# Unread matmuls in the slots of a recurrence and in front of the shared experts

## The chip, the core and the metric

The kernel runs on one core of a Trainium2 chip. Its engines are TensorE (PE, matrix products into PSUM), VectorE (DVE), ScalarE (ACT), GpSimd (POOL) and SyncE (SP, which issues DMAs). The engines run their own instruction streams and wait for each other by semaphores. TensorE's clock is granted by a throttle at one of two levels, 1.2 or 2.4 GHz; the profile calls it PEclk, 0.50 or 1.00. The metric is the device time of one execution in microseconds.

## The reference

A pre-norm decoder layer over x, 16 sequences of 256 tokens with 256 features, in float32, three blocks each with a residual:

```python
x = x + attention(layernorm(x))            # Fourier-domain attention
x = x + recurrent(layernorm(x), ctx, ctx)  # below
x = x + moe(layernorm(x))                  # 8 experts, top 2, and shared experts

def step(carry, xs):                       # 256 times, one token of all 16 sequences
    r = decay * r + kt * vt
    inp = (qt * r) @ Wi.T + bi
    gate = sigmoid(inp @ Wg.T + bg)
    blended = gate * state + (1 - gate) * inp
    state = tanh(blended @ A.T + inp @ Bm.T)
    out = state @ Wo.T + bo
# moe: softmax scores of 8 experts, the best two, a capacity per expert,
# silu(x We_gate) * (x We_up) We_down by expert, and the same form for the shared experts
```

Only `state` runs from step to step. Everything else of the recurrence can be computed for many tokens at once.

## The kernel before, in words

`build` calls three functions one after the other: `attention`, `recurrence` and `ffn`. Each of them has a block of instruction streams, one for each engine, and all engines meet at the end of a block.

`recurrence` cuts the 256 steps into 16 spans (`NS`) of 16 steps (`T`). Each engine runs `program(turn, eng)`, which calls `turn(n, q)` for n from -3 (`-LEAD`) to 17 (`NS + BEHIND - 1`); turns 4 to 11 are a hardware loop, the others are written out, and only in those is `n` a Python integer. A turn has 16 slots t. In slot t of turn n, each engine does step t of span n if there is a span n (`here(n)`), and then a fixed share of the work of the spans around it. The order in each slot is written out by hand in each engine's `turn`.

The step is a loop over three engines. DVE makes `blend_hi` and `blend_lo` from the gate and the state (L879 to L882), PE multiplies them by the three f16 parts of A into the PSUM bank `acc` (L1090, 12 and 4 products of 16 columns), and ACT takes the tanh into `state` (L981), for which DVE waits.

The share of the other spans on PE, in slots of turn n: the output product of span n-1 (`project`, L1009 and its bias L1011, slots 0 to 3), the router scores of span n-2 (`score`, L1080, slots 4 to 7), the input product of span n+2 (`input_sums`, L1033, slots 4 to 7) into `in_i`, its gate product (`gate_sums`, L1055, slots 10 to 12), the sums that go into `acc` of span n+1 (`sum_inputs`, L1020, slots 0, 2, 8, 9, 11, 12, 14, and `sum_rest`, L1026, slots 8, 9, 13, 15), and transposes (`turn_in`, L1064, slots 13 and 14 of n+3; `turn_out`, L1072, slots 14 and 15 of n-1). DVE's `project` adds the output product to the residual (L848), statistics and normalising follow (L853 to L868, the power on POOL), then `turn_out`, ACT's copy `turned` (L940), the scores, and their copy to `logits` (L872). In turns near the ends the spans that don't exist fall away, and their slots carry less.

`keep_warm(n)` issues n products of `wxo_t` with itself into the bank `out_y`, whose result nobody reads. Before the change they stand at three places of the lead-in.

`ffn` starts with the routing (a chain of small operations on DVE, L1469 to L1505) beside the shared experts (`gate_up`, L1208, then `tanh` L1243, `gated` L1254 and L1256, `hidden_low` L1261, `down` L1223). `x_high` and `x_low` split the tokens into two parts first (L1230, L1235). Then come the routed experts (L1611 to L1643).

Of the kernel before, what the change touches and what calls it, by code (L numbers as in the profile page):

```python
# [7 lines left out]
P = 128  # L8
B, S, E = 16, 256, 256
# [5 lines left out]
F32 = mybir.dt.float32  # L15
# [69 lines left out]
T = SB * TT  # L85
# [599 lines left out]
def recurrence(nc, sb_, sem_, bank, resid, sums_all, tok3, logits, x2, mhalf, w, cols, ws_parts, ident, ones3, bias_parts):  # L685


    ctx = ExitStack()
    LEAD, BEHIND, AHEAD = 3, 2, 5
    NS, W = B, SB * P  # L690
    with ctx:
# [27 lines left out]
        in_t, in_i, in_z, out_y, out_t, out_l = bank[0], bank[1], bank[2], bank[5], bank[6], bank[7]  # L719
# [15 lines left out]
        def here(n):  # L735

            return not isinstance(n, int) or 0 <= n < NS
# [28 lines left out]
        with nc.Block() as block:  # L766
# [235 lines left out]
            def _(pe):  # L1002
# [34 lines left out]
                def take_high(i, q, n):  # L1037
                    if n == 0:
                        pe.wait_ge(inp_ready, i * 4 + 4)
                    nc.tensor.matmul(in_i[:, n * W:(n + 1) * W], minus[:, :], inp_hi[q][:, n, :], start=False, stop=True, skip_group_check=True).then_inc(inp_taken, 1)  # L1040
# [43 lines left out]
                def step(n, q, t):  # L1084
                    for ready, operand, count in ((hi_ready, blend_hi, 3), (lo_ready, blend_lo, 1)):
                        pe.wait_ge(ready, n * T + (t + 1))
                        for m in range(KB):
                            for i in range(count):
                                for k in range(KB):
                                    last = nc.tensor.matmul(acc[q][:, m, t, :], a_part[i][:, k, m * P:(m + 1) * P], operand[:, k, :], start=False, stop=False, skip_group_check=True)  # L1090
                    last.then_inc(stepped, 1)

                def keep_warm(n):

                    for _ in range(n):
                        nc.tensor.matmul(out_y[:, 0:E], w["wxo_t"][:, 0, 0:P], w["wxo_t"][:, 0, :], start=True, stop=True)

                warm_up = {(-LEAD, 13): 16, (1 - LEAD, 4): 2, (1 - LEAD, 10): 2}
                inputs_in = {0: (0,), 2: (1,), 8: (2, 3), 9: (4, 5), 11: (6, 7), 12: (8, 9), 14: (10, 11)}
                rest_in = {8: 0, 9: 1, 13: 2, 15: 3}  # L1100

                def turn(n, q):
                    if isinstance(n, int) and n == -1:
                        pe.wait_ge(cast, 9)
                    for t in range(T):
                        if isinstance(n, int):
                            keep_warm(warm_up.get((n, t), 0))
                        if here(n):
                            step(n, q, t)
                        if t < 4 and here(n - 1):  # L1110
                            project(n - 1, 1 - q, t // 2, t % 2)
                        if 4 <= t < 8 and here(n - 2):
                            score(n - 2, (t - 4) // 2, t % 2)
                        if 4 <= t < 8 and here(n + 2):
                            input_sums(n + 2, (t - 4) // 2, t % 2)
                        if 10 <= t < 13 and here(n + 2):
                            gate_sums(n + 2, q, t - 10)
                        if t == 10 and here(n + 2):
                            for half in range(KB):
                                take_high(n + 2, q, half)  # L1120
                        if here(n + 1):
                            for c in inputs_in.get(t, ()):
                                sum_inputs(n + 1, 1 - q, c)
                            if t in rest_in:
                                sum_rest(n + 1, 1 - q, rest_in[t])
                        if t in (13, 14) and here(n + 3):
                            turn_in(n + 3, t - 13)
                        if t in (14, 15) and here(n - 1):
                            turn_out(n - 1, t - 14)
                program(turn, pe)  # L1130


def ffn(nc, a, sb, sem, bank, resid, rows_all, xt_all, logits, out, w, ws_parts, ident, dispatched, tok3):

    ctx = ExitStack()
    with ctx:
        slot = [sb(f"slot_rank{k}", [P, NT], U32, ctx) for k in range(2)]
        shared = shared_experts(nc, lambda name, shape, dt=F32: sb(name, shape, dt, ctx), lambda name: sem(name, ctx), bank, resid, xt_all, ws_parts)
        experts = expert_weights(nc, a, lambda name, shape, dt=F32: sb(name, shape, dt, ctx), lambda name: sem(name, ctx), w)
        routing = route_and_share(nc, a, lambda name, shape, dt=F32: sb(name, shape, dt, ctx), lambda name: sem(name, ctx), bank, rows_all, logits, slot, dispatched, resid, out, w, shared, experts)  # L1140
        routed = routed_experts(nc, lambda name, shape, dt=F32: sb(name, shape, dt, ctx), lambda name: sem(name, ctx), bank, ident, dispatched, out, experts, tok3, shared, routing)
        with nc.Block() as block:
            @block.sync
            def _(sp):
                routing.sync(sp)
                for i in range(0, B - 4, 2):
                    routing.store(sp, i)
                routed.sync(sp)

            @block.scalar  # L1150
            def _(act):
                routing.scalar(act)
                routed.scalar(act)

            @block.tensor
            def _(pe):
                routing.tensor(pe)
                routed.tensor(pe)

            @block.gpsimd  # L1160
            def _(pool):
                routing.gpsimd(pool)
                routed.gpsimd(pool)

            @block.vector
            def _(dve):
                routing.vector(dve)
                routed.vector(dve)
# [176 lines left out]
    return experts  # L1345


def route_and_share(nc, a, sb, sem, bank, rows_all, logits, slot, dispatched, resid, out, w, shared, experts):

    spare = [w[name][:, k, :] for name in ("wi_t", "wg_t", "a_t", "bm_t", "wxo_t") for k in range(KB)]  # L1350

# [61 lines left out]
        shared.act_turn(act, B - 1, 1, last=True)  # L1413

    def tensor(pe):
        for h in range(2):
            shared.gate_up(pe, 0, 0, h, True)
        for h in range(2):
            shared.gate_up(pe, 1, 1, h, False)
        pe.wait_ge(masks_ready, 1)  # L1420
        pe.wait_ge(step, COUNTS_READY)
        for m, rows in enumerate((total_bf, upto, picked)):
            last = nc.tensor.matmul(bank[0][:, 0:NT * NEXP], masks[:, m, :], rows[:, :], start=(m == 0), stop=(m == 2))
        last.then_inc(counted, 1)
        shared.down(pe, 0, 0, True)
        with pe.Fori(1, B // 2) as pair:
            for q in range(2):
                shared.pe_turn(pe, pair * 2 + q, q)
# [88 lines left out]
    routing = Stages()  # L1517
# [274 lines left out]
```

## Time and profile before

| | us |
|---|---|
| median of 3 timed runs | 957.89 |
| lowest, highest | 955.03, 958.03 |
| the profiled execution | 959.92 |
| its span | 958.0 |
| PE busy | 883.3 (92%) |
| DVE busy | 632.1 (66%) |
| ACT busy | 424.2 (44%) |
| POOL busy | 337.9 (35%) |
| mean granted clock | 0.952 |

The span runs from the first to the last instruction of one profiled execution. The attention ends at about 265 us of it, the recurrence runs from 266 to 604, the experts from there to the end. A busy TensorE is not one at its peak: its records overlap, and a product at 1.2 GHz counts as busy for longer than the same at 2.4.

### The profile page before, as it was taken

To read this page: it belongs to the slowest core of one execution; us is meant where nothing else is said; L and a number is where in the kernel's file an instruction comes from. 1 tells how busy PE (TensorE), PEld (TensorE's weight loads), DVE (VectorE), ACT (ScalarE), POOL (GpSimd) and SP (SyncE) were. 2 spreads that over 40 slices of the span, in tenths; PEclk is the share of its full clock that TensorE was granted. 3 is DMA by queue.
4 is the path that set the end of the run, shared out by engine and by line. 5 is a ranking of instruction groups with operands and counts; after the bars stand their busy time and mean duration, and the time that the engine had idled before them with its cause. 6 is when DMAs were issued, how large, how long until landed. Compare 5 with 4: busy or idle time off the path is not lost. (4 is left out here: it accounts for less than half of the span.)

```text
span 958.0 us, 25202 instructions
## 1 busy us (share of the span) xinstructions
PE 883.3 (92%) x9129; PEld 786.7 (82%) x9129; DVE 632.1 (66%) x1886; ACT 424.2 (44%) x1011; POOL 337.9 (35%) x352
## 2 busy tenths in 40 slices
PE   1769999999989999999999997789999999999994
PEld 1557777777767888888888876789999999999994
DVE  5537888877744677777777655676667566666662
ACT  2355656566333334444443422233333355555552
POOL 4114344443430001001100100057784056666675
PEclk8798999999997999999999986799999999999997
DMA  5399300000020000100010000223432577677544
GB/s 153 97 289 414 127 11 22 22 22 22 23 78 1 24 25 25 40 28 22 22 44 12 14 25 13 87 87 127 144 126 44 121 131 136 129 139 139 97 80 49
DMA packets 77965, 76.85 MB, mean 80 GB/s; under 512 B 20538, under 2 KB 74062, under 8 KB 76622
## 3 DMA queue, kind: packets, MB, share of 16 engines
q1 hardware_dynamic: 62692, 58.14, 20.4%
q0 software_dynamic: 14592, 17.33, 9.8%
q8 instruction: 40, 0.66, 0.3%
q10 hardware_dynamic: 618, 0.54, 0.2%
q14 instruction: 23, 0.19, 0.1%
HBM read 34.94 MB, written 38.93 MB: 77 GB/s over the span
## 5 line engine op out<-in xcount | busy, mean ns | idle before, releaser
L1590 POOL DMA_INDIRECT out<-tok,slot_beside x80 | 125.9, 1574 | 97.0 <-ACT tok L1691 54.1
L1090 PEld LDWEIGHTS bank<-blend_hi,a_part 128*128 128x128 f16 x3072 | 103.9, 97 | 43.9 <-DVE blend_hi L879 33.2
L981 ACT ACTIVATE state<-bank 128x32 f32<-128x32 f32 x256 | 50.5, 197 | 171.9 <-PE bank L1090 169.4
L1090 PE MATMUL bank<-blend_hi,a_part 128*128 128x16 f16 x3072 | 117.2, 170 | 8.0 <-DVE blend_hi L879 7.9
L879 DVE TENSOR_TENSOR blend_hi<-gate,state 128x32 f16<-128x32 f32 x256 | 49.2, 192 | 78.7 <-ACT state L981 77.0
L796 POOL TENSOR_SCALAR ve_in<-mv_in 128x2 f32<-128x2 f32 x16 | 3.5, 218 | 227.9 <-DVE mv_in L838 227.9
L1437 POOL DMA_INDIRECT dispatched<-tok,slot_rank x64 | 66.5, 1039 | 44.1 <-DVE slot_rank L1466 24.9
L1090 PE MATMUL bank<-blend_lo,a_part 128*128 128x16 f16 x1024 | 64.0, 171 | 0.0
L882 DVE TENSOR_TENSOR blend_lo<-blend,blend_hi 128x32 f16<-128x32 f32 x256 | 49.1, 192 | 8.9
L338 POOL TENSOR_TENSOR ctx_sq<-tok 128x512 f32 (+1 forms) x16 | 16.7, 1042 | 102.7 <-DVE sums_all L527 79.0
L603 PE MATMUL bank<-fwd,xn 128*128 128x256 f32 x128 | 34.1, 414 | 19.7 <-DVE xn L456 19.7
L1708 ACT ACTIVATE shared_hid_hi<-tok 128x512 fp32r<-128x512 f32 x40 | 25.3, 632 | 59.1 <-DVE tok L1740 59.1
L880 DVE TENSOR_TENSOR blend<-gate,state 128x32 f32<-128x32 f32 x256 | 47.3, 185 | 0.0
L1033 PE MATMUL bank<-ret,wi_t 128*128 128x256 f32 x128 | 45.7, 450 | 1.5 <-DVE ret L825 1.5
L1742 DVE TENSOR_TENSOR shared_hid_lo<-tok,shared_hid_hi 128x512 fp32r<-128x512 f32 x40 | 27.7, 693 | 28.0 <-ACT shared_hid_hi L1708 28.0
L603 PEld LDWEIGHTS bank<-fwd,xn 128*128 128x128 f32 x128 | 25.2, 207 | 25.1 <-DVE xn L456 10.9
L1249 ACT ACTIVATE shared_hid_hi<-shared_h 128x512 fp32r<-128x512 f32 x32 | 20.2, 632 | 57.3 <-DVE shared_h L1256 57.3
L1009 PE MATMUL bank<-wxo_t,state 128*128 128x256 f32 x128 | 45.6, 443 | 0.0
L1090 PEld LDWEIGHTS bank<-blend_lo,a_part 128*128 128x128 f16 x1024 | 43.7, 97 | 0.0
L1026 PE MATMUL bank<-rest,a_half 128*128 128x256 f32 x128 | 43.4, 422 | 0.0
L629 PE MATMUL bank<-wqk_hi,fxt_hi 128*128 128x512 f32 x64 | 25.8, 485 | 16.1 <-DVE bias_parts L493 16.1
L1738 DVE SCALAR_TENSOR_TENSOR tok<-tok,bank 128x512 f32<-128x512 f32 x40 | 27.5, 688 | 18.6 <-ACT tok L1704 18.6
(293 smaller groups left out, 2795.8 us busy)
## 6 DMA issues: line engine op xcount, KB each, us to landing
dispatched<-zeros SPq DMA_DIRECT2D x10, 1088.0 KB, 17.1
tok<-dispatched SPq DMA_DIRECT2D x40, 256.0 KB
resid<-in_x SPq DMA_DIRECT2D x16, 256.0 KB, 2.6
tok<-in_ctx_t SPq DMA_DIRECT2D x2, 2048.0 KB, 11.9
x_after_attention<-resid SPq DMA_DIRECT2D x16, 256.0 KB, 2.1
resid<-x_after_attention SPq DMA_DIRECT2D x16, 256.0 KB, 2.7
tok<-xf SPq DMA_DIRECT2D x16, 256.0 KB, 2.5
out<-resid SPq DMA_DIRECT2D x64, 64.0 KB
```

The source lines that it names most:

```text
L603: last = nc.tensor.matmul(bank[0][:, m * S:(m + 1) * S], xn[:, k, m * P:(m + 1) * P], fwd[:, k, :], start=(k == 0), stop=(k == SB - 1))
L879: nc.vector.tensor_tensor(blend_hi[:, :, :], gate[q][:, :, t, :], before, ALU.mult).then_inc(hi_ready, 1)
L880: nc.vector.tensor_tensor(blend[:, :, :], gate[q][:, :, t, :], before, ALU.mult).then_inc(blended, 1)
L882: nc.vector.tensor_tensor(blend_lo[:, :, :], blend[:, :, :], blend_hi[:, :, :], ALU.subtract).then_inc(lo_ready, 1)
L981: nc.scalar.activation(state[q][:, :, t, :], acc[q][:, :, t, :], ACT.Tanh, scale=1.0 / (A_UP * UP)).then_inc(tanh_done, 1)
L1009: nc.tensor.matmul(out, state[q][:, k, s * (T // SB):(s + 1) * (T // SB), :], w["wxo_t"][:, k, :], start=(k == 0), stop=False)
L1026: nc.tensor.matmul(acc[q][:, n].rearrange("p t b -> p (t b)"), a_half[:, k, n * P:(n + 1) * P], rest[q][:, k, :], start=False, stop=False, ...
L1033: last = nc.tensor.matmul(in_i[:, n * W:(n + 1) * W], w["wi_t"][:, k, n * P:(n + 1) * P], ret[:, k, :], start=(n == 0 and k == 0), stop=Fa ...
L1090: last = nc.tensor.matmul(acc[q][:, m, t, :], a_part[i][:, k, m * P:(m + 1) * P], operand[:, k, :], start=False, stop=False, skip_group_ch ...
L1437: nc.gpsimd.indirect_dma_start(out=dispatched, out_offset=bass.IndirectOffsetOnAxis(slot[k][:, n:n + 1], 0), in_=rows_all[:, n, :], in_off ...
L1590: nc.gpsimd.indirect_dma_start(out=rows_out, out_offset=bass.IndirectOffsetOnAxis(beside[:, j, k, 1:2].bitcast(U32), 0), in_=yo[j % ECH][: ...
L1742: nc.vector.tensor_tensor(flat(hid_lo[q][:, :, :]), tile, flat(hid_hi[q][:, :, :]), ALU.subtract).then_inc(hid_lo_ready, 1)
```

## The change

`keep_warm` gets the bank to write as an argument. In turns before 0 it stands where it stood, ahead of the slot's work, with three more in slot 4 of turn -1. In turn 0 one stands behind the step in slots 0 to 3, into `out_y`. In turn 14 (`NS - 2`) one stands behind the step in slots 4, 5, 6, 7 and 10, in turn 15 in slots 4 to 15, into `in_i`, whose spans have all been served by then. Turn 16 (`NS`) gets six in slot 8, turn 17 one in slot 0. Six products of `ident` with itself into bank 1 open TensorE's stream in `ffn`. No wait and no semaphore is added or removed, and no other engine's stream changes.

```diff
--- before.py
+++ after.py
@@ -1090,12 +1090,16 @@
                                     last = nc.tensor.matmul(acc[q][:, m, t, :], a_part[i][:, k, m * P:(m + 1) * P], operand[:, k, :], start=False, stop=False, skip_group_check=True)
                     last.then_inc(stepped, 1)
 
-                def keep_warm(n):
+                def keep_warm(n, into):
 
                     for _ in range(n):
-                        nc.tensor.matmul(out_y[:, 0:E], w["wxo_t"][:, 0, 0:P], w["wxo_t"][:, 0, :], start=True, stop=True)
-
-                warm_up = {(-LEAD, 13): 16, (1 - LEAD, 4): 2, (1 - LEAD, 10): 2}
+                        nc.tensor.matmul(into[:, 0:E], w["wxo_t"][:, 0, 0:P], w["wxo_t"][:, 0, :], start=True, stop=True)
+
+                warm_up = {(-LEAD, 13): 16, (1 - LEAD, 4): 2, (1 - LEAD, 10): 2, (-1, 4): 3}
+                warm_up.update({(0, t): 1 for t in range(4)})
+                warm_down = {(NS - 2, t): 1 for t in (4, 5, 6, 7, 10)}
+                warm_down.update({(NS - 1, t): 1 for t in range(4, T)})
+                warm_down.update({(NS, 8): 6, (NS + 1, 0): 1})
                 inputs_in = {0: (0,), 2: (1,), 8: (2, 3), 9: (4, 5), 11: (6, 7), 12: (8, 9), 14: (10, 11)}
                 rest_in = {8: 0, 9: 1, 13: 2, 15: 3}
 
@@ -1104,9 +1108,14 @@
                         pe.wait_ge(cast, 9)
                     for t in range(T):
                         if isinstance(n, int):
-                            keep_warm(warm_up.get((n, t), 0))
+                            if n < 0:
+                                keep_warm(warm_up.get((n, t), 0), out_y)
                         if here(n):
                             step(n, q, t)
+                        if isinstance(n, int):
+                            if n == 0:
+                                keep_warm(warm_up.get((n, t), 0), out_y)
+                            keep_warm(warm_down.get((n, t), 0), in_i)
                         if t < 4 and here(n - 1):
                             project(n - 1, 1 - q, t // 2, t % 2)
                         if 4 <= t < 8 and here(n - 2):
@@ -1137,7 +1146,7 @@
         slot = [sb(f"slot_rank{k}", [P, NT], U32, ctx) for k in range(2)]
         shared = shared_experts(nc, lambda name, shape, dt=F32: sb(name, shape, dt, ctx), lambda name: sem(name, ctx), bank, resid, xt_all, ws_parts)
         experts = expert_weights(nc, a, lambda name, shape, dt=F32: sb(name, shape, dt, ctx), lambda name: sem(name, ctx), w)
-        routing = route_and_share(nc, a, lambda name, shape, dt=F32: sb(name, shape, dt, ctx), lambda name: sem(name, ctx), bank, rows_all, logits, slot, dispatched, resid, out, w, shared, experts)
+        routing = route_and_share(nc, a, lambda name, shape, dt=F32: sb(name, shape, dt, ctx), lambda name: sem(name, ctx), bank, rows_all, logits, slot, dispatched, resid, out, w, ident, shared, experts)
         routed = routed_experts(nc, lambda name, shape, dt=F32: sb(name, shape, dt, ctx), lambda name: sem(name, ctx), bank, ident, dispatched, out, experts, tok3, shared, routing)
         with nc.Block() as block:
             @block.sync
@@ -1345,7 +1354,7 @@
     return experts
 
 
-def route_and_share(nc, a, sb, sem, bank, rows_all, logits, slot, dispatched, resid, out, w, shared, experts):
+def route_and_share(nc, a, sb, sem, bank, rows_all, logits, slot, dispatched, resid, out, w, ident, shared, experts):
 
     spare = [w[name][:, k, :] for name in ("wi_t", "wg_t", "a_t", "bm_t", "wxo_t") for k in range(KB)]
 
@@ -1413,6 +1422,8 @@
         shared.act_turn(act, B - 1, 1, last=True)
 
     def tensor(pe):
+        for _ in range(6):
+            nc.tensor.matmul(bank[1][:, 0:P], ident[:, :], ident[:, :], start=True, stop=True)
         for h in range(2):
             shared.gate_up(pe, 0, 0, h, True)
         for h in range(2):
```

## Rows read from the trace of the kernel before

**Rows 1.** The first line of the page: the span and its instructions.

```profile
span 958.0 us, 25202 instructions
```

**Rows 2.** Windows: stretch, length, busy time (count) by engine, PEclk, DMA share, GB/s.

```profile
293.60:296.90 3.30, 1.97 (x50) 1.59 (x51) 2.48 (x13) 0.91 (x4) 0.00 (x0) 1.00 0.00 0
297.00:307.00 10.00, 10.00 (x129) 7.62 (x127) 3.60 (x22) 2.77 (x11) 0.93 (x2) 0.50 0.01 2
337.00:341.00 4.00, 4.00 (x65) 3.37 (x65) 2.79 (x16) 0.79 (x4) 0.00 (x0) 1.00 0.01 4
567.30:570.00 2.70, 2.31 (x53) 1.91 (x53) 2.60 (x11) 0.39 (x2) 0.17 (x1) 1.00 0.00 0
583.70:597.20 13.50, 10.38 (x147) 8.18 (x147) 6.69 (x33) 3.18 (x11) 0.97 (x2) 0.50 0.07 22
597.40:600.70 3.30, 0.87 (x7) 0.66 (x8) 1.77 (x8) 0.00 (x0) 0.93 (x2) 1.00 0.00 0
600.80:610.90 10.10, 7.08 (x32) 6.61 (x31) 5.53 (x13) 2.65 (x5) 0.45 (x2) 0.50 0.51 154
627.70:630.10 2.40, 0.04 (x1) 0.00 (x0) 2.26 (x6) 0.00 (x0) 0.43 (x1) 1.00 0.00 0
631.50:634.80 3.30, 3.30 (x17) 3.30 (x17) 2.81 (x5) 0.61 (x2) 2.69 (x3) 0.50 0.30 109
```

**Rows 3.** Timeline of TensorE in the lead-in: start, duration, engine, line, operation, count, idle.

```profile
266.11 7.14 PE L1096 MATMUL bank<-wxo_t 128*128 128x256 f32 x32 [1.18 <-PEq L267]
...
275.25 1.99 PE L1033 MATMUL bank<-ret,wi_t 128*128 128x256 f32 x8
...
283.30 3.66 PE L1033 MATMUL bank<-ret,wi_t 128*128 128x256 f32 x8 [1.46 <-DVE ret L825]
```

**Rows 4.** Timeline of TensorE in spans 0 and 1: the first part of single slots.

```profile
296.86 0.48 PE L1090 MATMUL bank<-blend_hi,a_part 128*128 128x16 f16 x12 [0.52 <-DVE blend_hi L879]
...
307.87 0.46 PE L1090 MATMUL bank<-blend_hi,a_part 128*128 128x16 f16 x12
...
318.09 0.46 PE L1090 MATMUL bank<-blend_hi,a_part 128*128 128x16 f16 x12
...
322.49 0.46 PE L1090 MATMUL bank<-blend_hi,a_part 128*128 128x16 f16 x12
...
326.05 0.46 PE L1090 MATMUL bank<-blend_hi,a_part 128*128 128x16 f16 x12
```

**Rows 5.** Timeline of TensorE in spans 13 to 15: the first part of single slots.

```profile
539.74 0.46 PE L1090 MATMUL bank<-blend_hi,a_part 128*128 128x16 f16 x12
...
544.35 0.45 PE L1090 MATMUL bank<-blend_hi,a_part 128*128 128x16 f16 x12
...
558.18 0.46 PE L1090 MATMUL bank<-blend_hi,a_part 128*128 128x16 f16 x12
...
562.59 0.46 PE L1090 MATMUL bank<-blend_hi,a_part 128*128 128x16 f16 x12 [0.29 <-DVE blend_hi L879]
...
578.22 0.46 PE L1090 MATMUL bank<-blend_hi,a_part 128*128 128x16 f16 x12
...
583.73 0.49 PE L1090 MATMUL bank<-blend_hi,a_part 128*128 128x16 f16 x12 [0.29 <-DVE blend_hi L879]
...
591.57 0.49 PE L1090 MATMUL bank<-blend_hi,a_part 128*128 128x16 f16 x12
```

**Rows 6.** Timeline of TensorE and VectorE behind the last slot.

```profile
592.49 2.05 PE L1009 MATMUL bank<-wxo_t,state 128*128 128x256 f32 x4
...
596.70 0.76 DVE L848 TENSOR_TENSOR resid<-bank,resid 128x256 f32<-128x256 f32 x2 [4.86 <-PE bank L1011]
...
600.26 0.91 PE L1072 MATMUL bank<-ident,xf 128*128 128x128 f32 x4 [2.43 <-DVE xf L868]
...
603.77 0.17 DVE L872 COPY logits<-bank 128x16 f32<-128x16 f32 x1 [3.24 <-PE bank L1080]
...
612.10 0.69 DVE L1254 SCALAR_TENSOR_TENSOR shared_h<-shared_h,bank 128x512 f32<-128x512 f32 x1 [1.89 <-ACT shared_h L1243]
```

## The prediction

> **What bounds the kernel now.** I read the windows of the clock first, then the timeline of TensorE slot by slot, then the chain of waits at the end. The span is 958.0 us [rows 1]. TensorE leads almost everywhere, and what this change can touch is its clock, which has two levels: PEclk 1.00 is 2.4 GHz, 0.50 is 1.2 GHz. The reader should see in rows 2 that the low level does not follow idle time of any length. It comes behind stretches in which the slots of the recurrence carry little more than the sixteen 16-column matmuls of the step: 1.97 us busy of 3.30 (293.60:296.90), and then 0.50 for all of 297 to 307. Where each slot also carries a wide matmul the stretch is busy throughout and the clock stays at 1.00 (337:341) [rows 2]. The same happens in span 14 (2.31 busy of 2.70 at 567.30, with only pairs of short matmuls in slots 11 and 12), and behind slot 7 of span 15, where the clock is low from 583.70 to 597.20, and again from 600.80 to 610.90 [rows 2].
>
> Who sets the pace: a slot of the recurrence is a closed loop of DVE, PE, ACT. With nothing else in it, it lasts 1.10 us at the full clock, (562.59-558.18)/4, and 1.12 at the low one, (591.57-583.73)/7 [rows 5]. So a bare slot hardly feels the clock; a slot with wide matmuls does. After the routing TensorE works densely up to the routed experts' last tile, in the same order as before, so what is saved ahead of that arrives at the end in full.
>
> **The price of one filler.** A `keep_warm` matmul is 128x256 in f32 and leaves two records. Sixteen of them, 32 records, take 7.14 us: 0.44 each at full clock. At low clock eight records of the same shape take 3.66 against 1.99, so a filler costs 0.9 there [rows 3]. Slots 4 to 7 of span 1 carry exactly one such f32 product each and last (322.49-318.09)/4 = 1.10 us [rows 4]: a filler alone in a warm slot fits under the loop and is free. With the two small router products beside it a slot is like those of span 13: (544.35-539.74)/4 = 1.15 instead of 1.10 [rows 5]. That is +0.20 per four slots.
>
> **Lead-in.** Three fillers, 1.3 us, go into a 1.46 us wait for DVE's `ret` ahead of input_sums, which then ran at the low clock: 3.66 instead of 1.99 [rows 3]. The fillers fit in the wait. If the clock holds, ACT gets span 1's input sums 1.67 earlier; the six products that PE does between them and the gate products shorten less than ACT's way, which takes back 0.1. This lies on the path to slot 0, since the first blend stands behind span 1's tanh on DVE. **-1.5**, between 0 and -1.7.
>
> **Span 0.** Fillers in slots 0 to 3, which held nothing or one short product: free by the above. They give these slots what slots 0 to 3 of span 1 have. From slot 4 to slot 11 span 0 needs 307.87-296.86 = 11.01 us, span 1, warm and with the same work, 326.05-318.09 = 7.96 [rows 4]. **-3.0**.
>
> **Span 14 and the start of 15.** Fillers in slots 4 to 7 (+0.20) and 10 (free). From slot 8 of span 14 to slot 3 of span 15 there are 578.22-562.59 = 15.63 us for eleven slots [rows 5]. Warm, seven of them take 1.10, and four (8, 9, 15, and 0 behind it), with an f32 product and two short ones or two transposes, take about 1.16: 12.35. **-3.3, net -3.1.**
>
> **Span 15.** Fillers in slots 4 to 15. Slots 4 to 7 +0.20; slots 8 to 13 turn from 1.12 to 1.10, -0.1; behind slots 14 and 15 the filler stands with two transposes (0.44+0.22), +0.1, and the last of them stands before the output product: PE is now free 0.44+0.66 = 1.1 us after the last step starts, against 592.49-591.57 = 0.92 [rows 5, 6], +0.2. **Net +0.4.**
>
> **Behind the last slot.** From the start of the output product to DVE's sum 596.70-592.49 = 4.21 us at low clock [rows 6]. Eight f32 records at 0.22 and two bias products at 0.12 are 2.0, and 0.2 to DVE: **-2.0**. Then DVE, POOL and DVE need 600.26-596.70 = 3.56 us until the next transposes [rows 6]. Into this go span 14's scores (0.9) and six fillers (2.6), 3.5 together: covered with nothing to spare, so I allow **+0.05**. At the low clock they would last 6.9 and delay the transposes by 3.3. From transposes to logits 603.77-600.26 = 3.51 us; warm, the transposes need 0.6 instead of 0.91 and the scores 1.0 instead of 1.9: **-1.15**. The single filler between fits in ACT's copy.
>
> **In front of the shared experts.** Six f32 products with the identity, half as wide as a filler, 0.22 each, 1.3 in all, run while DVE makes the first x_lo (about 1.8 us): free. The first two blocks of 24 products then start warm. What this buys is not the 2.3 us that PE saves: DVE's chain takes over, which waited 1.89 us for the first block (612.10) [rows 6] and is busy without a gap from there until the routing is done. **-1.9.** Everything behind shifts with it.
>
> **An open term.** The low stretch at 631.50 comes after a wait of 2.4 us (627.70:630.10) [rows 2] that the change does not touch; it costs about 1.7 (24 products take 4.5 instead of 2.9). This one execution can't tell whether such a wait always brings a fall, so it may be gone or stay when all before it shifts, and a new one may come at the first wait for DVE: 0, bounds -1.7 and +1.7.
>
> **Sum.** 1.5+3.0+3.1-0.4+2.0-0.05+1.15+1.9 = 12.2 us. The profiled execution took 959.92, 1.9 more than its span [rows 1], which gives 947.7. The three timed runs have their median 2.0 lower, at 957.89, and one at 955.03; the difference is of the size of one or two low stretches, which would be the open term or the lead-in's. From the median it is 945.7. I take 946.0, nearer to the median since it is what is compared.
>
> **A rule that speaks against it.** In rows 2 the clock fell at 297 although no wait of TensorE ahead of it was longer than half a microsecond (0.52 before slot 4 [rows 4]). The Trainium skill, page "TensorE: Matmul & The Clock Gate", section "HAM oscillation — how this bites in real kernels", tells the loss as one of idle gaps between bursts: the clock falls when TensorE waits for long. By that rule span 0 and spans 14 and 15 would have nothing to gain from fillers, and only the tail's real waits would (rival c). The trace disagrees at 297.
>
> **Rivals.** (a) *The thin slots stay too thin.* Slots 11 to 13 of span 14 get no filler, and the clock fell behind just these (570). If it still falls there, the six slots to slot 2 of span 15 keep about 2.0 us, or the lead-in keeps its 1.5: 948. For it: 2.31 of 2.70 busy was not enough. Against: slots 8 to 10 ahead are full now.
> (b) *The tail hides it.* The last spans' output and the router are chains of DVE, POOL and ACT; if the six fillers overrun the 3.56 us by half a microsecond and DVE's routing chain, not the first block, sets 612.10, then 2 of the tail's 5 us are not seen: 948. Against: that row's idle is released by ACT's tanh, which waits for PE.
> (c) *Only long waits of TensorE bring the clock down*: then spans 0, 14 and 15 gain nothing. Left are lead-in, output, transposes, scores and experts, 1.5+2.0+1.15+1.9 = 6.5, less the fillers' 0.6 in slots 4 to 7 and behind: 952. Against: the fall at 297.
> (d) *Slower: the fillers don't hold the clock and are paid at the low price*, 0.9 each. A cold slot with one lasts about 1.4: 21 slots at +0.3 are 6.3; the six in the tail 3.3; the identity products 0.8; the lead-in's three 1.3. Sum +11.7: 969.6. It decides as soon as one f32 product per slot does not keep 1.00. Against: 337:341 and slots 4 to 7 of span 1 at the warm 1.10.
> (e) *It doesn't do what it says*: losses elsewhere, low stretches that only change their place, cancel it, 957.
>
> **Chances.** Forecast 0.66, (a) 0.14, (b) 0.10, (c) 0.04, (d) 0.04, (e) 0.02. A change of this kernel is told from none at 0.3%, 2.9 us. Faster: forecast, (a), (b), (c), 0.94; same 0.02; slower 0.04. The range, 943 to 950.5, takes the open term on both sides, (a) and (b), and leaves (c), (d), (e) out with their 0.1.
>
> **What would show it.** PEclk 1.00 from the lead-in to the shared experts without a break; slots 4 to 11 of span 0 in 8.0 us; slot 8 of span 14 to slot 3 of span 15 in 12.4; from the last step to the logits' copy about 9.3 us (603.77-591.57 = 12.2 now); no idle of DVE before the first gated product. 74 more records on TensorE (31 fillers and six identity products, two each). I am wrong if slots with a filler take over 1.2 us, if the transposes start more than 3.7 us after DVE's sum, or if the shifted routing chain brings a new low stretch while TensorE waits for DVE.

## The result

The changed kernel takes 948.9 us (median of 4 runs, 948.2 to 949.9) against 956.5 (4 runs, 955.0 to 958.0) for the one before: a ratio of 0.9917, with a 95% interval of 0.9901 to 0.9934. That is 7.6 us less. Three further comparisons, below, gave 7.7, 8.4 and 9.7. The forecast was 946.0, and its sum of 12.2 us was too large by 4.6. That the time is off by only 2.9 is in part luck: the forecast started from a median of 957.9 for the kernel before, 1.4 above the 956.5 measured beside the changed kernel, and so a base that was too high took back part of a gain that was too large.

From the page of the kernel after: span and instructions, busy time of TensorE, and its granted clock in 40 slices.

```profile
span 948.0 us, 25350 instructions
...
PE 885.1 (93%) x9203; PEld 788.2 (83%) x9203; DVE 632.0 (67%) x1886; ACT 424.2 (45%) x1011; POOL 337.9 (36%) x352
...
PEclk8898999999999999999999999999999999999997
```

The span is 10.0 us shorter than that of [rows 1], and the profiled execution took 949.92 against 959.92. So trace against trace the gain is 10.0, and the medians show 7.6: this difference is the first thing to explain.

The windows of the kernel after, columns as in [rows 2]:

```profile
291.50:307.00 15.50, 15.50 (x270) 12.34 (x269) 8.84 (x48) 5.46 (x21) 0.92 (x2) 1.00 0.01 2
554.00:565.40 11.40, 11.04 (x201) 9.26 (x200) 8.41 (x43) 3.35 (x13) 1.50 (x2) 1.00 0.01 2
565.60:568.90 3.30, 3.30 (x43) 2.89 (x40) 1.19 (x7) 0.39 (x2) 0.00 (x0) 0.50 0.26 83
569.00:596.00 27.00, 25.87 (x344) 20.20 (x341) 14.10 (x68) 7.96 (x25) 2.32 (x6) 1.00 0.06 21
596.30:599.50 3.20, 3.20 (x17) 3.17 (x16) 2.72 (x6) 0.86 (x2) 0.00 (x0) 0.50 0.47 115
599.70:617.70 18.00, 16.87 (x137) 16.16 (x136) 16.54 (x34) 4.99 (x9) 0.00 (x0) 1.00 0.23 78
617.80:620.10 2.30, 0.00 (x0) 0.00 (x0) 2.16 (x6) 0.00 (x0) 0.44 (x1) 1.00 0.00 0
620.20:623.50 3.30, 3.30 (x15) 3.30 (x16) 3.20 (x7) 1.56 (x3) 2.69 (x3) 0.50 0.20 74
623.60:630.00 6.40, 6.40 (x55) 6.40 (x55) 4.57 (x8) 2.27 (x4) 4.88 (x6) 1.00 0.25 92
```

The low stretch of span 0 (297 to 307 in [rows 2]) is gone, and so are the one that began in slot 8 of span 14 and the one in span 15. Three are left: 565.6 (slots 14 and 15 of span 14), 596.3 (in front of the shared experts) and 620.2, behind a wait of 2.3 us in which TensorE did nothing (617.8).

Single rows of TensorE and VectorE in the same trace, in order of time:

```profile
282.37 1.46 PE L1096 MATMUL bank<-wxo_t 128*128 128x256 f32 x6
...
284.01 1.99 PE L1033 MATMUL bank<-ret,wi_t 128*128 128x256 f32 x8 [0.18 <-DVE ret L825]
...
291.55 0.45 PE L1090 MATMUL bank<-blend_hi,a_part 128*128 128x16 f16 x12
...
291.95 0.68 PE L1096 MATMUL bank<-wxo_t 128*128 128x256 f32 x2
...
292.61 0.46 PE L1090 MATMUL bank<-blend_hi,a_part 128*128 128x16 f16 x12
...
566.67 0.51 PE L1090 MATMUL bank<-blend_hi,a_part 128*128 128x16 f16 x12
...
567.15 1.20 PE L1026 MATMUL bank<-rest,a_half 128*128 128x256 f32 x2
...
568.57 0.51 PE L1090 MATMUL bank<-blend_hi,a_part 128*128 128x16 f16 x12
...
586.37 1.03 PE L1009 MATMUL bank<-wxo_t,state 128*128 128x256 f32 x4
...
588.52 0.76 DVE L848 TENSOR_TENSOR resid<-bank,resid 128x256 f32<-128x256 f32 x2 [3.09 <-PE bank L1011]
...
592.08 0.76 PE L1072 MATMUL bank<-ident,xf 128*128 128x128 f32 x4
...
594.62 0.17 DVE L872 COPY logits<-bank 128x16 f32<-128x16 f32 x1 [2.28 <-PE bank L1080]
...
602.10 0.69 DVE L1263 SCALAR_TENSOR_TENSOR shared_h<-shared_h,bank 128x512 f32<-128x512 f32 x1 [0.58 <-ACT shared_h L1252]
```

The three fillers (six records, 282.37) fill the wait for `ret` down to a rest of 0.18, and input_sums takes 1.99 instead of 3.66 [rows 3]. A slot with a filler and a short product lasts 292.61-291.55 = 1.06 us. At 567.15 two f32 records take 1.20: here the clock is low, and the slot lasts 568.57-566.67 = 1.90. The first gated product (602.10) still waits 0.58 for ACT, against 1.89 before [rows 6].

Where the time went, worked out from the timelines of six traces (narrow and all_filled are experiments, below). All marks are starts: of ACT's tanh of a slot, or of the row named. The last row holds the wait of 2.4 us for DVE; the change has nothing in it.

| us | before, 1st trace | before, 2nd | after, 1st | after, 3rd | narrow | all_filled |
|---|---|---|---|---|---|---|
| start to input_sums(0) | 275.25 | 274.85 | 275.94 | 275.91 | 275.31 | 275.86 |
| to slot 0 of span 0 | 17.83 | 16.17 | 16.19 | 16.17 | 16.17 | 16.20 |
| slots 0 to 4, span 0 | 4.42 | 4.41 | 4.41 | 4.41 | 4.75 | 4.40 |
| slots 4 to 11, span 0 | 10.97 | 9.77 | 7.92 | 7.92 | 10.32 | 7.94 |
| span 1 to slot 0 of 14 | 240.09 | 239.94 | 240.03 | 239.99 | 239.95 | 240.06 |
| slots 4 to 8, span 14 | 4.40 | 4.42 | 4.41 | 4.40 | 4.71 | 4.40 |
| slot 8 of 14 to slot 3 of 15 | 15.64 | 15.43 | 13.44 | 12.36 | 15.50 | 12.50 |
| slots 3 to 15, span 15 | 13.36 | 13.37 | 13.24 | 13.26 | 15.64 | 13.25 |
| last step to DVE's sum | 4.49 | 4.41 | 2.70 | 2.70 | 5.22 | 2.70 |
| sum to logits copy | 7.07 | 7.26 | 6.10 | 6.11 | 6.10 | 6.10 |
| logits to first gated product | 8.33 | 7.86 | 7.48 | 6.68 | 7.47 | 6.78 |
| first to second `down` | 12.67 | 12.88 | 12.88 | 11.41 | 11.41 | 11.41 |

From before's first trace to the first of after the rows give 1.64+3.05+2.20+0.12+1.79+0.97+0.85 = 10.6 less, and 0.69+0.21 more (the attention's end and the last row); the spans say 10.0.

### The profile page after: what moved, and what is told of

Read it like the earlier page. It is cut to its first block and busy times, and to the rows that moved or that the text cites. A ratio compares the mean times of both kernels' runs of the same rounds, so it can differ in the third digit from the quotient of the medians.

```text
span 948.0 us, 25350 instructions
## 1 busy us (share of the span) xinstructions
PE 885.1 (93%) x9203; PEld 788.2 (83%) x9203; DVE 632.0 (67%) x1886; ACT 424.2 (45%) x1011; POOL 337.9 (36%) x352
## 5 line engine op out<-in xcount | busy, mean ns | idle before, releaser
L603 PEld LDWEIGHTS bank<-fwd,xn 128*128 128x128 f32 x128 | 25.2, 208 | 26.8 <-DVE xn L456 12.5
L1009 PE MATMUL bank<-wxo_t,state 128*128 128x256 f32 x128 | 42.8, 419 | 0.0
L1033 PE MATMUL bank<-ret,wi_t 128*128 128x256 f32 x128 | 41.9, 417 | 0.2 <-DVE ret L825 0.2
L1026 PE MATMUL bank<-rest,a_half 128*128 128x256 f32 x128 | 41.1, 402 | 0.0
```

Of the source, the lines that this page charges most:

```text
L603: last = nc.tensor.matmul(bank[0][:, m * S:(m + 1) * S], xn[:, k, m * P:(m + 1) * P], fwd[:, k, :], start=(k == 0), stop=(k == SB - 1))
L1009: nc.tensor.matmul(out, state[q][:, k, s * (T // SB):(s + 1) * (T // SB), :], w["wxo_t"][:, k, :], start=(k == 0), stop=False)
```

## The experiments

**before_again: the kernel before, a second trace.** No edit.

> The kernel before, once more, for a second trace. Theory P (the low stretches of the clock do not fall at the same places in every execution): the time is 955 to 958, and this trace differs from the first by one or two low stretches, 1.1 to 1.7 us each, so that the first trace (959.92) overstated what fillers can give back. Rival Q (the low stretches are the same in every execution): the same seven low stretches stand at the same places within 0.5 us, and the 3 us between the timed runs come from elsewhere, such as DMA in the attention.

Measured: 956.51 us (10 runs, 953.8 to 961.1), ratio 1.0002 (0.9983 to 1.0022); the other runs of before beside it went from 953.6 to 959.1 (24 runs). The span of this trace is 954.6, 3.4 us below the first. Its windows:

```profile
281.40:284.00 2.60, 1.13 (x6) 0.99 (x6) 2.36 (x8) 0.96 (x2) 0.00 (x0) 1.00 0.21 72
284.00:295.70 11.70, 9.86 (x125) 8.26 (x123) 5.26 (x24) 4.75 (x14) 0.93 (x2) 1.00 0.01 1
295.90:302.60 6.70, 6.70 (x90) 5.10 (x89) 2.38 (x16) 1.54 (x6) 0.42 (x2) 0.50 0.01 2
558.70:572.20 13.50, 12.80 (x170) 10.58 (x169) 7.15 (x38) 2.48 (x11) 0.92 (x2) 0.50 0.07 22
579.20:592.70 13.50, 10.32 (x159) 8.03 (x157) 6.87 (x34) 3.38 (x12) 0.97 (x2) 0.50 0.07 22
596.30:606.30 10.00, 6.71 (x29) 6.18 (x30) 5.64 (x14) 2.65 (x5) 0.45 (x2) 0.50 0.43 128
627.00:630.20 3.20, 3.20 (x17) 3.20 (x16) 3.13 (x6) 0.81 (x2) 2.47 (x2) 0.50 0.24 87
```

The lead-in has no low stretch here, span 0 has 6.8 us of it instead of 10.2, and spans 14 and 15 have one piece of 13.6 and one of 13.7. The row of input_sums in this trace:

```profile
282.91 1.99 PE L1033 MATMUL bank<-ret,wi_t 128*128 128x256 f32 x8 [1.47 <-DVE ret L825]
```

The wait ahead of it is 1.47 us, as long as in the first trace (1.46 [rows 3]), and the products took 1.99 instead of 3.66. The same program with the same wait brings the clock down in one execution and not in the other. Theory P holds: the places differ by execution. The first trace was at the slow end: of the 34 runs of this kernel here, one took longer than its 959.92. Of the 12.2 us that I read from it, the lead-in's (1.66) and part of span 0's (1.20) are not there in this second execution. But this trace is at the light end as well. p_start, p_spans and p_tail, below, each leave parts of the kernel as they were before, and their traces count for those parts: the lead-in falls in two of four executions (17.83 and 17.85, against 16.17 and 16.17), and span 0 takes 11.0 in three of four.

**p_start: only the fillers of lead-in and span 0.**

```diff
-                warm_down = {(NS - 2, t): 1 for t in (4, 5, 6, 7, 10)}
-                warm_down.update({(NS - 1, t): 1 for t in range(4, T)})
-                warm_down.update({(NS, 8): 6, (NS + 1, 0): 1})
+                warm_down = {}
...
-        for _ in range(6):
-            nc.tensor.matmul(bank[1][:, 0:P], ident[:, :], ident[:, :], start=True, stop=True)
```

> Only the fillers of the lead-in (three) and of span 0 (four). Theory: slots 4 to 11 of span 0 take 8.0 us instead of 11.0 and the lead-in gives up to 1.6, so 3.0 to 4.6 us less than before. Rival (the parts don't add up): under 2 us.

Measured: 953.98 us (10 runs), ratio 0.9973 (0.9961 to 0.9985), 2.6 us less. In its trace slots 4 to 11 of span 0 take 7.94, as expected, the rest is as before. The median is below the expected 3.0 to 4.6 and above the rival's 2; the interval, 1.4 to 3.7 us, excludes neither. The traces give 2.7 for span 0 (10.97, 9.77, 10.98 and 10.95 without the fillers) and 0.8 for the lead-in on average, 3.5 in all.

**p_spans: only the fillers of spans 14 and 15.** The edit takes out `(-1, 4): 3`, the line of `(0, t)`, the line of `(NS, 8)` and the six identity products.

> Only the fillers of spans 14 and 15. Theory: slot 8 of span 14 to slot 3 of span 15 in 12.4 to 13.4 us instead of 15.6, and then nothing in span 15, but the output product starts warm: 2.0 more. In all 2.5 to 4.5 us less than before. Rival (the tail's fillers are needed too): under 1.5 us.

Measured: 952.16 us (5 runs), ratio 0.9944 (0.9923 to 0.9965), 4.4 us less (3.3 to 7.4). Slot 8 of span 14 to slot 3 of span 15 takes 13.24, and the way from the last step to DVE's sum 2.70: the output product runs warm because the slots ahead of it kept the clock, not because of the fillers behind it. The expectation held, at its upper end.

**p_tail: only the fillers behind the last slot and the six identity products.** The edit takes out the lead-in's three new fillers and those of spans 0, 14 and 15.

> Only the fillers behind the last slot and the six identity products in front of the shared experts. Theory: the clock is low when the last slot ends, the output product stays slow (4.2 us), the six fillers run partly at the low clock and overrun DVE's 3.6 us, the shared experts' first block gains up to 1.9: between 1 us slower and 2 us faster than before. Rival (each part is worth its own share of the sum): 3 us faster.

Measured: 953.60 us (8 runs, 950.5 to 957.3), ratio 0.9979 (0.9956 to 1.0002): 3.0 less by the medians, but the interval, 0 to 4.2, doesn't tell the two apart. In its trace the clock is low until 591.2, in the middle of the output product (3.76 us from the last step to the sum), and full from there on; from the sum to the logits 6.10 and to the first gated product 6.68, so this part gives up to 1.0 + 1.65 us once the clock is up. The theory's overrun did not come: the clock was up before the six fillers, and they fit. Part of the 3.0 is chance: slot 8 of span 14 to slot 3 of span 15 takes 14.56 in this trace and the last step to the sum 3.76, and neither has anything changed ahead of it. Theory and rival both stay open for its size. The three parts sum to 10.0 with wide intervals, the whole gives 7.6 to 9.7.

**after_again: the changed kernel, a second trace.** No edit.

> The changed kernel, once more, with more rounds and a second trace. Theory P (the low stretches do not fall at the same places in every execution, and the first trace of before was an unlucky one): 7 to 9 us less than before; the low stretch in slots 13 to 15 of span 14 or the one in front of the shared experts may be missing or lie elsewhere in this trace. Rival Q: they stand at the same three places, 565.5, 596.2 and 620.1, within 0.5 us.

Measured: 948.09 us (6 runs, 945.1 to 950.4), ratio 0.9912 (0.9889 to 0.9934), 7.7 less. The low stretches stand at 565.1, 595.9 and 619.7, each 0.3 to 0.4 us from the first trace: rival Q was right on the places in this one, theory P on the time. Two executions can be alike; the changed kernel's third trace, below, shows that they need not be.

**more14: fillers also in slots 11 and 12 of span 14.**

```diff
-                warm_down = {(NS - 2, t): 1 for t in (4, 5, 6, 7, 10)}
+                warm_down = {(NS - 2, t): 1 for t in (4, 5, 6, 7, 10, 11, 12)}
```

> The changed kernel with one more filler each in slots 11 and 12 of span 14, the two slots that carry only two short products. Theory (those slots are what lets the clock fall in span 14): no low stretch in span 14 in the trace, slot 8 of span 14 to slot 3 of span 15 in 12.4 to 12.8 us instead of 13.4, and 0.3 to 1.0 us less than the changed kernel. A slot with filler and two short products has 0.66 us of work for 0.66 us of room, at most 0.1 us longer. Rival (the fall comes from elsewhere, or the longer slots eat the gain): the same time as the changed kernel or more.

Measured: 947.09 us (6 runs, 945.9 to 948.1), ratio 0.9903 (0.9884 to 0.9922); the changed kernel beside it 948.09. The trace has no low stretch in span 14, and slot 8 of 14 to slot 3 of 15 takes 12.50. As expected, but not proof: the intervals overlap, and the changed kernel's third trace lacks this stretch too. Six traces have the 256-column fillers of spans 14 and 15 without these two (four of the changed kernel, p_spans, gap_filled): the stretch is there in five of them. It is in none of the three that have them (more14 and all_filled twice).

**gap_filled: eight more identity products in the wait of the shared experts' turn 2.**

```diff
+        shared.gate_up(pe, 2, 0, 0, False)
+        for _ in range(8):
+            nc.tensor.matmul(bank[2][:, 0:P], ident[:, :], ident[:, :], start=True, stop=True)
+        shared.gate_up(pe, 2, 0, 1, False)
+        shared.down(pe, 1, 1, False)
+        shared.pe_turn(pe, 3, 1)
-        with pe.Fori(1, B // 2) as pair:
+        with pe.Fori(2, B // 2) as pair:
```

> The changed kernel with the first pair of shared-expert turns written out and eight more identity products (128 columns, 1.7 us at full clock, 3.5 at the low one) in TensorE's wait of 2.4 us for DVE's gated product, ahead of turn 2's second gate_up. Theory: the low stretch behind this wait (631.4 in the kernel before, 620.1 after) is gone in the trace, the 24 products behind it take 2.9 us instead of 4.1 to 4.5, and the time is 1.0 to 1.7 us less than the changed kernel. Rival (the fall is rare and the traces happened to show it, or what PE gains is waited for elsewhere): within 0.5 us of the changed kernel.

Measured: 947.54 us (6 runs, 946.1 to 948.1), ratio 0.9907 (0.9889 to 0.9926). The timeline of TensorE in its trace:

```profile
616.67 1.95 PE L1439 MATMUL bank<-ident 128*128 128x128 f32 x16
619.23 0.51 PE L1217 MATMUL bank<-x_hi,ws_gate_t_hi 128*128 128x256 f32 x2 [0.62 <-DVE shared_h L1265]
```

The products fill the wait of 2.4 us to a rest of 0.62, the clock stays up, and from the first to the second `down` it takes 11.41 instead of 12.88: 1.47 us, the open term at its size. That the added products did this is not shown by one trace: p_spans, p_tail, narrow, more14 and the changed kernel's third trace have the 11.41 without them. The medians differ by 0.55 us, short of the theory's 1.0 to 1.7 and next to the rival's 0.5, so the time speaks for the rival.

**narrow: the fillers of spans 0, 14 and 15 with about the same busy time and few columns.**

```diff
+                def keep_busy(n, into):
+
+                    for _ in range(2 * n):
+                        nc.tensor.matmul(into[:, 0:8], w["wxo_t"][:, 0, 0:P], w["wxo_t"][:, 0, 0:8], start=True, stop=True)
...
-                                keep_warm(warm_up.get((n, t), 0), out_y)
-                            keep_warm(warm_down.get((n, t), 0), in_i)
+                                keep_busy(warm_up.get((n, t), 0), out_y)
+                            if n < NS:
+                                keep_busy(warm_down.get((n, t), 0), in_i)
+                            else:
+                                keep_warm(warm_down.get((n, t), 0), in_i)
```

> The changed kernel with each filler of spans 0, 14 and 15 replaced by two unread products of 8 columns: as many busy microseconds of TensorE in the slot (0.4) and the same short waits, but 16 columns streamed instead of 256. The fillers of the lead-in, behind the last slot and in front of the shared experts stay as they are. Theory (the clock falls when few columns are streamed): spans 0, 14 and 15 look as before, slots 4 to 11 of span 0 in 9.8 to 11.0 us, slot 8 of span 14 to slot 3 of span 15 in 14.5 to 15.6, low stretches there; the time is 4.5 to 7 us more than the changed kernel, 952.5 to 955. Rival (the clock follows TensorE's busy or idle time): like the changed kernel, 947 to 949, no low stretch in span 0.

Measured: 957.60 us (12 runs, 955.9 to 960.0), ratio 1.0015 (1.0004 to 1.0026) to before, 9.6 us more than the changed kernel beside it. Windows of its trace, two stretches and what followed each:

```profile
290.90:293.90 3.00, 2.93 (x62) 2.80 (x60) 1.86 (x9) 0.59 (x3) 0.00 (x0) 1.00 0.00 0
294.10:304.10 10.00, 10.00 (x130) 7.89 (x131) 4.13 (x25) 2.57 (x11) 0.76 (x2) 0.50 0.01 2
577.60:580.70 3.10, 3.10 (x66) 3.10 (x63) 1.96 (x11) 1.11 (x4) 0.00 (x0) 1.00 0.03 5
580.80:597.70 16.90, 16.90 (x200) 15.75 (x199) 6.99 (x35) 3.38 (x12) 0.93 (x2) 0.50 0.06 17
```

Before both falls TensorE was busy almost without a break by the profile, 2.93 of 3.00 and 3.10 of 3.10 us. The first stretch still holds one 256-column product of one record; from 577.60 on there are only products of 16 and 8 columns. The clock fell all the same, to 0.50 for the next 10 and 17 us. Rows of the timeline, from slots of spans 0 and 15:

```profile
291.30 0.59 PE L1101 MATMUL bank<-wxo_t 128*128 128x8 f32 x4
...
587.66 0.47 PE L1090 MATMUL bank<-blend_hi,a_part 128*128 128x16 f16 x12
...
588.09 1.00 PE L1101 MATMUL bank<-wxo_t 128*128 128x8 f32 x4
...
588.94 0.47 PE L1090 MATMUL bank<-blend_hi,a_part 128*128 128x16 f16 x12
```

In span 0, warm, four narrow records take 0.59; in span 15, cold, 1.00, and the slot lasts 588.94-587.66 = 1.28 us instead of 1.10. So the clock doesn't follow busy or idle time as the profile counts it: at the same places the 256-column fillers held it and the 8-column ones didn't. The rival fell. The theory's sign was right and its size too small (9.6 against 4.5 to 7): it left out that the cold narrow fillers lengthen the slots of span 15, 15.64 us instead of 13.25 (table), and that the clock is still low in the output product (5.22). The narrow fillers also cost something at the full clock: four slots take 4.75 and 4.71 instead of 4.41 and 4.40. So they kept TensorE busy for no less time than the wide ones did.

**all_filled and all_filled_2: both additions and one more filler.** The edits of more14 and gap_filled, and `(NS + 1, 8): 1`. **after_third and after_4: the changed kernel beside them.** No edit.

> The changed kernel with both additions of the runs before (fillers in slots 11 and 12 of span 14; eight identity products in the wait of the shared experts' turn 2) and one more filler in slot 8 of turn 17, behind the last scores, against the low stretch in front of the shared experts. Theory (each low stretch that is left costs 0.8 to 1.7 us in the executions that have it): no low stretch between the attention and the end, 10.0 to 11.5 us less than before, 945 to 946, with a spread of 1 us or less between its runs. Rival (the additions don't add up, as the changed kernel's low stretches are absent from most executions anyway): 947, as each of the two gave alone.

> The changed kernel on the same chip, to compare the other two with it. Theory: 8 us less than before, within 1 us. Rival: none of its own; if it is 10 us less, the first comparison's 7.6 was chance.

> The changed kernel with all three additions, once more, for the spread of its runs. Theory (what is left in the changed kernel are low stretches that some executions have and some don't): all runs within 1.6 us of each other around 947, none above 948.5. Rival (the spread has another source, such as the DMA at the start): runs from 945 to 950.5, as the changed kernel.

> The changed kernel beside it. Theory: a spread of 4 us or more, 946 to 950.5, with its fastest runs as fast as those of the kernel with the additions. Rival: a spread as narrow as that kernel's, and then 1 us slower throughout.

Measured: all_filled 947.03 us (5 runs, 946.2 to 947.7), ratio 0.9906 (0.9892 to 0.9921), and the second time 945.90 (6 runs, 945.4 to 947.5), ratio 0.9886 (0.9864 to 0.9908). The changed kernel: 947.96 (6 runs, 946.3 to 950.6), ratio 0.9923 (0.9903 to 0.9942), and 948.22 (6 runs, 947.1 to 949.4), ratio 0.9906 (0.9884 to 0.9927). Windows of all_filled's second trace from the last spans on:

```profile
552.00:563.00 11.00, 11.00 (x197) 9.58 (x196) 7.63 (x39) 3.85 (x14) 1.51 (x2) 1.00 0.01 2
563.00:590.00 27.00, 26.96 (x394) 21.41 (x394) 15.40 (x79) 7.04 (x26) 1.88 (x4) 1.00 0.07 22
590.00:600.00 10.00, 9.12 (x66) 7.67 (x65) 6.48 (x16) 3.25 (x6) 0.45 (x2) 1.00 0.44 131
600.00:620.00 20.00, 17.95 (x147) 17.22 (x146) 19.00 (x39) 5.92 (x11) 2.35 (x2) 1.00 0.14 46
```

Neither of its two traces has a low stretch between the attention and the last tile. All its 11 runs lie between 945.4 and 947.7 with a median of 946.8; the changed kernel's 22 runs between 945.1 and 950.6 with a median of 948.3. The two overlap at the fast end and not at the slow one, which fits the theory that the additions take away the executions with low stretches rather than make the fastest ones faster.

Against the expectations: all_filled was to give 945 to 946, 10.0 to 11.5 us less than before, with a spread of 1. It gave 947.0, 9.3 less, with a spread of 1.5, and so its rival's 947. The second time the spread was 2.1 instead of 1.6, and no run was above 948.5, as expected. The changed kernel beside it was to spread over 4 us or more and to reach the same fastest runs. It spread over 2.3, none of its six runs was below 947.1, and its median was 2.3 above that of all_filled: here the rival, as narrow and slower throughout, is nearer. after_third held, 8.4 us less. So all_filled is the fastest version that I have, by 0.9 and 2.3 us of the medians beside each other, but whether it gains on the best executions or only on the spread is not settled. Nor does the spread by itself show low stretches: the six runs of gap_filled spread over 2.0 us, and its trace has two of them (564.8 and 595.5).

The windows of the changed kernel's third trace (span 944.6), which has no filler more than the first:

```profile
274.00:292.00 18.00, 16.43 (x106) 13.44 (x106) 7.22 (x24) 7.76 (x18) 3.43 (x6) 1.00 0.21 55
292.00:312.00 20.00, 19.95 (x341) 15.68 (x340) 11.93 (x65) 7.16 (x27) 0.93 (x2) 1.00 0.01 2
552.00:563.00 11.00, 10.82 (x195) 9.26 (x193) 7.15 (x38) 4.04 (x15) 1.23 (x2) 1.00 0.01 4
563.00:590.00 27.00, 26.78 (x405) 21.18 (x406) 15.95 (x79) 7.06 (x26) 1.74 (x5) 1.00 0.07 22
590.00:600.00 10.00, 8.68 (x63) 7.47 (x62) 6.15 (x15) 3.25 (x6) 0.87 (x3) 1.00 0.42 131
600.00:620.00 20.00, 16.13 (x131) 15.38 (x130) 18.97 (x40) 5.92 (x11) 1.97 (x2) 1.00 0.14 46
620.00:640.00 20.00, 20.00 (x169) 20.00 (x168) 14.27 (x22) 7.08 (x12) 15.43 (x16) 1.00 0.40 125
```

PEclk is 1.00 in all of them. This execution took 946.52; the other three traced ones of the changed kernel, each with three low stretches, took 949.35 to 949.92. The first gated product waits for nothing here:

```profile
600.16 0.69 DVE L1263 SCALAR_TENSOR_TENSOR shared_h<-shared_h,bank 128x512 f32<-128x512 f32 x1
```

And the row behind the wait for DVE, first in this trace, then in the first trace of the changed kernel:

```profile
618.22 0.50 PE L1217 MATMUL bank<-x_hi,ws_gate_t_hi 128*128 128x256 f32 x2 [2.43 <-DVE shared_h L1265]
```

```profile
620.15 0.80 PE L1217 MATMUL bank<-x_hi,ws_gate_t_hi 128*128 128x256 f32 x2 [2.40 <-DVE shared_h L1265]
```

The wait is 2.43 us in the one and 2.40 in the other. The first product behind it takes 0.50 and 0.80: the longer wait brought no fall, the shorter did.

## Why the prediction was right in its direction and too large

**What held.** The mechanism: the clock fell behind the bare slots, one wide unread product per slot keeps it up there, and this is free inside the loop. Span 0: forecast 7.96 us for slots 4 to 11, measured 7.92 to 7.95 in the traces of the changed kernel, -3.05. Lead-in: -1.5 forecast, 17.83 to 16.19 = -1.64. From the last step to DVE's sum: -2.0+0.2 forecast, 4.49 to 2.70 = -1.79. From the sum to the logits: -1.15+0.05 forecast, -0.97; the six fillers fit in the 3.56 us, 592.08-588.52 in the trace after. From before's first trace to the changed kernel's third the touched terms of the table make 1.66+3.05+3.28+0.10+1.79+0.96+1.65 = 12.5 us. The forecast's 12.2 is this difference: a slow execution of before against a clean one of after.

**What failed first: the step "Sum", the base it was made on.** The seven low stretches of one trace were summed as if each execution had them. The second trace of before shows what was wrong: the lead-in's fall was absent (16.17), span 0 lost 1.85 and not 3.05. With that trace as base and the first of after as the other end, the touched terms are 1.85+1.99+0.13+1.71+1.16+0.38 = 7.2, which with the term behind it unchanged is near the measured 7.6. That is one pair again, and this trace of before is at the light end. Averaged over all traces in which a part stands as before, three or four for each, against the four of the changed kernel, the table's rows make 0.8+2.7+2.1+0.1+1.5+1.1+0.7+0.3 = 9.3, against the 7.6 to 9.7 of the four comparisons. The text had seen that the timed median lay 2.0 us below the profiled execution and named low stretches as the likely cause, but took it off the time before and not off the gain as well. Taken off both, 12.2-2.0 = 10.2 from 957.9 would have been 947.7.

**Second: the span 14 term.** -3.3 was forecast, 15.63 to 12.35. The third trace of after has 12.36; the first, second and fourth have 13.4, as the clock still falls behind slots 11 to 13, though slots 4 to 10 ahead of them were full. This is rival (a), at 1.1 us where 2.0 was given.

**Third: the shared experts.** -1.9 was forecast, measured -0.85 in the first trace and -1.65 in the third. DVE's chain in front of the first gated product does take over, as forecast: in the third trace this product has no wait left. In the first trace the clock falls at 596, so that the first block takes 4.1 us instead of 2.9. Six identity products were not enough in this execution.

**Small ones.** The +0.20 each for slots 4 to 7 of spans 14 and 15 did not come: 4.41 and 4.40. The router's records behind a wide product take 0.28 for two instead of 0.37, and the work fits. The open term was rightly left at 0: its fall is there in three of the changed kernel's four traces, at 1.47 us.

**The rivals.** (a) came in three of the changed kernel's four traces, at half its size. (b) fell, the six fillers fit. (c) fell with span 0 and p_spans, where fillers between short waits gained what (c) said they couldn't, and with narrow: a TensorE busy throughout was throttled. The Trainium skill, page "TensorE: Matmul & The Clock Gate", section "HAM oscillation — how this bites in real kernels", ties such losses to idle gaps between bursts. This case's trace does not agree that a gap is needed: 3.10 of 3.10 us busy and then 0.50, and the measurement decides. (d) fell for wide fillers. narrow comes near it with another filler: longer slots, a clock that still falls in all three spans, and 1.2 us slower than before, although the fillers of the lead-in and the tail were still in. (e) fell.

**Still open.** What decides in an execution whether the same wait brings a fall was not settled; the traces show that the length of the wait alone does not (1.46 and 1.47, 2.40 and 2.43, with different outcomes). The slowest executions are not explained either: two runs of after_third with the same mean granted clock, 0.977, took 946.28 and 950.59, and no run of the changed kernel above 950 was traced. The stretch ahead of the recurrence varies as well: input_sums(0) starts between 274.3 and 276.1 in the traces, with no change there; 0.7 of it went against the change in the first pair.

## What to carry to other kernels

Sum a gain in granted clock over several executions of the kernel before, not over one trace: one profile with seven low stretches overstated this one by 2.5 to 4.6 us of 12.2, while each single term was sized to within 0.3 between that trace and a clean one of the changed kernel. To hold the clock in a latency-bound loop, put wide products into the slots' waits, one per slot, and only as long as the wait is; fillers of few columns that kept TensorE busy at least as long cost time here and did not keep the clock up. Slots that look covered, here two with a pair of short products, are where the clock still fell in most executions. Filling them too gave 947.1 against 948.1 with overlapping intervals, so a gain from them is likely and not shown.

## What the runs showed of the hardware

The granted clock fell behind a stretch in which TensorE was busy for 3.10 of 3.10 us with products of 8 and 16 columns (narrow, 577.60 to 580.70), and in the same slots stayed at the full level where each held one product of 256 columns in f32 (569.00 to 596.00 of the changed kernel). The same wait in the same program, 1.46 and 1.47 us, or 2.43 and 2.40, was followed by a fall in one execution and not in another; 34 executions of the kernel before, taken beside each other, spread over 7.5 us (953.6 to 961.1). The 11 of all_filled, whose two traces have no low stretch between the attention and the last tile, spread over 2.4 (945.37 to 947.74). A bare slot of the recurrence lasts 1.10 us at 2.4 GHz and 1.12 at 1.2.
